# Attention in a decoder layer: where VectorE sums outputs and takes reciprocals, and where ScalarE applies the affine

**Profiler page.** How to read it: one execution, slowest core, us unless ns; L and a number is a source line. 1 busy time by engine, 2 the same in 40 slices (tenths; PEclk the granted TensorE clock), 3 DMA queues, 4 the chain that set the end, 5 groups by cost and what they waited for, 6 DMA issues and landing times. The chain is left out here.

```text
span 4104.7 us, 81919 instructions
## 1 busy us (share of the span) xinstructions
PE 3818.0 (93%) x25920; PEld 3390.3 (83%) x25920; DVE 2833.9 (69%) x5986; ACT 2749.2 (67%) x7632; POOL 2010.0 (49%) x2048
## 2 busy tenths in 40 slices
PE   5999999999999968999999999999859999999998
PEld 4888878887888857888888888888759999999997
DVE  4777877887788766777777777777635555555555
ACT  4777777777777754555555555555547777777776
POOL 5566556655655633555555555555433333333332
PEclk9999999999999989999999999999879999999999
DMA  3544454455445434454454454454421111111111
GB/s 106 113 106 92 104 120 98 92 113 117 92 96 118 108 91 124 107 133 117 107 133 116 107 129 120 108 128 119 100 78 62 50 50 50 50 55 50 61 50 45
DMA packets 146101, 391.60 MB, mean 95 GB/s; under 512 B 20084, under 2 KB 24820, under 8 KB 144244
## 3 DMA queue, kind: packets, MB, share of 16 engines
q1 hardware_dynamic: 146052, 390.99, 37.9%
HBM read 139.25 MB, written 50.86 MB: 46 GB/s over the span
## 5 line engine op out<-in xcount | busy, mean ns | idle before, releaser
L1654 ACT ACTIVATE e_diff<-e_diff,e_dcol 128x256 f32<-128x256 f32 x1024 | 508.5, 501 | 119.7 <-DVE e_diff L1704 119.3
L1704 DVE TENSOR_TENSOR e_diff<-e_recon_bank,e_xT 128x512 f32<-128x512 f32 x512 | 334.4, 687 | 359.6 <-PE e_recon_bank L1833 329.2
L1022 ACT ACTIVATE r_sT_hi<-r_scores 128x384 fp32r<-128x384 f32 x512 | 252.2, 493 | 470.6 <-DVE r_scores L1131 468.1
L1612 POOL TENSOR_TENSOR e_h_lo<-e_h,e_h_hi 128x256 fp32r<-128x256 f32 x256 | 192.9, 754 | 564.6 <-ACT e_h L1647 564.6
L367 ACT ACTIVATE a_prob<-a_scores,a_nmax 128x256 f32<-128x256 f32 x512 | 244.4, 477 | 305.8 <-DVE a_nmax L454 303.1
L1140 DVE TENSOR_TENSOR r_sT_lo<-r_scores,r_sT_hi 128x384 fp32r<-128x384 f32 x512 | 282.3, 551 | 163.3 <-ACT r_sT_hi L1022 163.2
L303 POOL TENSOR_TENSOR a_rstd<-a_var,a_power 128x16 f32<-128x16 f32 x128 | 386.5, 3020 | 10.0
L45 PE MATMUL a_proj<-a_w_hi,a_xt_hi 128*128 128x512 f32 x768 | 323.3, 421 | 68.7 <-DVE a_w_lo L554 32.3
L1131 DVE TENSOR_TENSOR r_scores<-r_scores,r_mtab 128x256 f32<-128x256 f32 x512 | 218.3, 426 | 184.6 <-PE r_scores L1295 184.4
L468 DVE TENSOR_TENSOR a_pT_lo<-a_probT,a_pT_hi 128x384 fp32r<-128x384 f32 x512 | 282.5, 552 | 79.5 <-ACT a_pT_hi L374 79.5
L45 PE MATMUL e_enc_bank<-e_xT_hi,e_enc_hi 128*128 128x256 f32 x1024 | 295.4, 289 | 25.1 <-POOL e_xT_lo L1607 19.6
(11 more groups left out here) (239 smaller groups left out, 14122.4 us busy)
## 6 DMA issues: line engine op xcount, KB each, us to landing
a_stack<-a_qkT SPq DMA_DIRECT2D x384, 256.0 KB, 5.1
r_stack<-r_qkT SPq DMA_DIRECT2D x384, 256.0 KB, 4.3
r_xbuf<-x SPq DMA_DIRECT2D x65, 512.0 KB, 6.8
a_xt_raw<-xT SPq DMA_DIRECT2D x33, 512.0 KB, 7.7
r_ct_raw<-ctxT SPq DMA_DIRECT2D x33, 512.0 KB, 4.7
a_xtok<-x SPq DMA_DIRECT2D x32, 512.0 KB, 8.1
x<-a_x_sb SPq DMA_DIRECT2D x32, 512.0 KB, 5.8
x<-r_xbuf SPq DMA_DIRECT2D x32, 512.0 KB, 3.0
```

The source lines that it names most:

```text
L1022: act.activation(sT_hi[:, k], SB[k][:, 0:3 * P], ACT.Copy).then_inc(s_shi, 1)
L1654: last = act.activation(diff[:, k, c * T:(c + 1) * T], diff[:, k, c * T:(c + 1) * T], ACT.Square, bias=dcol[:, at:at + 1], accum_out=sq[:, ...
L1704: dve.tensor_tensor(diff[:, k], RB[k][:], xT[:, par, 2 * k:2 * k + 2].rearrange("p c t -> p (c t)"), ALU.subtract).then_inc(s_diff, 1)
```

**Starting point.**

| what | value |
|---|---|
| median of 3 runs | 4105.74 us (4104.71 to 4106.15) |
| the profiled execution: its time, its span | 4106.53 us, 4104.7 us |
| busy over the span: TensorE, VectorE, ScalarE, GpSimd | 3818.0, 2833.9, 2749.2, 2010.0 us |
| attention, 50 to 1500 us: TensorE busy | 1346.14 of 1450 us |
| attention, 50 to 1500 us: VectorE, ScalarE, GpSimd busy | 1143.93, 1106.25, 848.14 us |
| granted TensorE clock in that stretch | 0.99 |

**Computes.**

```python
k = (x @ Wk.T).reshape(b, t, h, s)
q = (x @ Wq.T).reshape(b, t, h, s)
v = (x @ Wv.T).reshape(b, t, h, s)
k = _ln(k, kln_w, kln_b)
q = _ln(q, qln_w, qln_b)
dot = jnp.einsum('bqhs,bkhs->bhqk', q, k) * scalefactor
dot = jnp.where(causal, -jnp.inf, dot)
attn = jax.nn.softmax(dot, axis=-1)
out = jnp.einsum('bhqk,bkhs->bqhs', attn, v).reshape(b, t, e)
return out @ Wu.T
...
x = _layernorm(x + _L0_attn_ref(x, ...), axis=-1)
```

**Modification.** VectorE's `out_sum` leaves the start of odd slots and goes behind `prob_lo` of the even slot before, that in which ScalarE copies the same bank's low rows. The reciprocals and their widening move from the end of slot 1 to slot 0, ahead of that slot's sum. On ScalarE the affine of a turned q or k stands between a projection's copy and its square (both occur in slot 6 only), and so also ahead of the value copy (both in slot 8).

```diff
-        SUM_SLOTS = {7: 0, 9: 1, 11: 2, 13: 3, 15: 4, 1: 5, 3: 6, 5: 7}
...
                 act.activation(qkn[:, g], PB[g % 2][:], ACT.Copy).then_inc(s_raw, 1)
+
+            def square(hj, par, g):
+                n = 2 * hj + par
                 act.wait_ge(s_raw, 4 * n + g + 1)
                 act.activation(PB[g % 2][:], PB[g % 2][:], ACT.Square, scale=float(S) ** -0.5).then_inc(s_sq, 1)
...
                         if s in QK_SLOTS:
                             raw(*n, QK_SLOTS.index(s))
+                        if s in TURN_SLOTS:
+                            affine(*n, TURN_SLOTS.index(s))
+                        if s in QK_SLOTS:
+                            square(*n, QK_SLOTS.index(s))
                         if s in V_SLOTS:
                             value_hi(*n, V_SLOTS.index(s))
-                        if s in TURN_SLOTS:
-                            affine(*n, TURN_SLOTS.index(s))
...
             for g in range(4):
                 raw(0, 0, g)
+                square(0, 0, g)
...
                     if prev and s - 1 in U_SLOTS:
                         residual(*before(hj, par), U_SLOTS.index(s - 1))
-                    if s in SUM_SLOTS and (prev or s > 5) and (here or s <= 5):
-                        out_sum(*((hj, par) if s > 5 else before(hj, par)), SUM_SLOTS[s])
                     if prev and s - 1 in R_SLOTS:
                         normalise(*before(hj, par), R_SLOTS.index(s - 1))
                     if here:
                         row_max(16 * (2 * hj + par) + s, s % 4)
                     if (prev or s >= 3) and (here or s < 3):
                         prob_lo(earlier(hj, par, s, 3)[0], (s - 3) % 2)
-                    if prev and s == 1:
+                    if prev and s == 0:
                         reciprocals(*before(hj, par))
                         widen(*before(hj, par))
+                    if s in OUT_SLOTS and (prev or s > 5) and (here or s <= 5):
+                        out_sum(*((hj, par) if s > 5 else before(hj, par)), OUT_SLOTS[s])
```

**Predicted.** The prediction took attention to be bound by a VectorE-ScalarE loop that TensorE follows. Losses of 2.6 less 1.03 give about 1.6 us per batch, times about 30 batches 48 us, taken as 44: 4150 us, range 4105 to 4176.

**Effect.** Change in run time: +2.0%.

The changed kernel took 4186.11 us (median of 4 runs, 4182.01 to 4189.42), beside 4105.37 us for the kernel before: a ratio of 1.0196, 95% interval 1.0183 to 1.021. It is 80.7 us slower, where 44 us were forecast, and lies above the range of 4105 to 4176 us.

What follows compares the result with a forecast made beforehand.

Steps and rivals of the forecast that it cites:

- the closed loop that sets attention's time: Attention: row maximum, exponentials, low rows, sum, next row maximum; VectorE waits 185.9 us for low rows, TensorE follows.
- reciprocal and widening in slot 0: Slot 0: reciprocal (0.34 us) and widening copy (0.69 us) fill the sum's 1.13 us wait; about 1.03 us gained per batch.
- sum of slot 12: idle for the low rows: Slot 12: the gap was full before, so the early sum's wait loses 1.13 us per batch.
- sum of slot 14: idle for the low rows: Slot 14: idle was 0.24 us before, so the early sum's 1.13 us wait loses 0.89 us per batch.
- sum of slot 10: idle for the low rows: Slot 10: the residual had filled the gap down to 0.53 us; about 0.6 us lost per batch.
- this reorder would end waits of 0.2 and 0.7 us per batch: Affine ahead of square and value copy ends these TensorE waits; little gain, as TensorE follows and ScalarE's total stays.
- a sum behind `prob_lo` meets a wait for the low rows: End of even slots: the sum waits 1.13 us, because its low rows follow the same slot's exponentials.
- the sums of slots 2, 4, 6 and 8 change nothing: Slots 2, 4, 6 and 8: no other VectorE work lay in the gap before, so no gain or loss.
- the loop has slack in slots 10 to 15: Rival: TensorE sets the time there, losses vanish, 1 to 1.5 us gained per batch, 4070 us; faster by over 0.2%: 0.14.
- the loss is the idle times of VectorE and nothing else: Attention: no work removed, only waits filled or opened count; 2.6 us lost less 1.03 gained, about 1.6 us per batch.
- the residual behind its sum holds up TensorE's turn in slot 11: Slot 11: the residual, now after its sum, also delays TensorE's turn; no size given.

**Why the direction was right and the size too small.**

**The main cause.** Three of the sums that moved, those of slots 10, 12 and 14, now make VectorE stand idle until ScalarE has copied the low rows, where before other VectorE work lay in that time; VectorE and ScalarE form the closed loop that sets attention's time. With only these three sums put back to the odd slots the changed kernel took 4073.66 us, 0.9917 of the time before (0.9901 to 0.9934), instead of 4186.11 us: they are worth 112 us, of which the idle times themselves make up 83 us, a VectorE instruction that collides with one of GpSimd's about 15 us, and TensorE's low clock about 15 us. The rest of the change, put together, is a gain of 33 us.

**Part by part.** The time from 4106.5 us (before) to 4186.1 us is bridged by differences between measured kernels:

| part | forecast, us | measured, us |
|---|---|---|
| reciprocal and widening in slot 0 (with the affine and the early sums of slots 0, 2, 4, 6 and 8) | -32 | -32.8 |
| sum of slot 12: idle for the low rows | +35 | +36.5 |
| sum of slot 12: VectorE's layer norm step beside GpSimd's subtraction | not seen | +15.0 |
| sum of slot 14: idle for the low rows | +28 | +28.3 |
| sum of slot 10: idle for the low rows | +19 | +18.0 |
| sum of slot 10: TensorE's low clock | not seen | +14.7 |
| all | +49 | +79.7 |

The forecast column is the per-batch term of the forecast (1.03, 1.13, 0.89, 0.6 us) times 31 batches. The forecast itself took 44 us where its terms come to 48 or 49, and gave no reason. The changed kernel was measured beside runs of the kernel before with a median of 4105.4 us, hence 79.7 and not 80.7. The 36.5 is 51.5 less the 15.0 of the step, which was measured in a kernel where the sum of slot 14 was early too.

The traces bear the split out. In the middle of attention one batch follows the other after 45.18 us in the kernel before, 44.15 with the three sums put back, 45.73 with that of slot 12 alone early, 46.61 with that of slot 14 early too, and 47.21 with all three early and TensorE kept busy in its new idle time. The steps are -1.03, +1.58, +0.88 and +0.60 us; in the 1.58, VectorE's wait for the low rows grew by 1.07 us and its layer norm step by 0.54.

**The steps that held.** That VectorE and ScalarE form a loop that TensorE follows: reordering ScalarE's affine alone took 7.6 us from TensorE's waits and the kernel stayed the same (1.0003, 0.9993 to 1.0012). That this reorder would end waits of 0.2 and 0.7 us per batch did not hold: it took about 0.26 us from them. That a sum behind `prob_lo` meets a wait for the low rows: the changed kernel shows 1.13, 0.86 and 1.13 us in slots 10, 12 and 14 (1.06 in slot 12 with the clock at 1.00), where 1.13 was forecast for each. That the sums of slots 2, 4, 6 and 8 change nothing: their waits are 1.13, 0.86, 0.86 and 1.13 us before and after. That the reciprocal and the widening vanish in such a wait in slot 0: the sum there has no idle left. That "the loop has slack in slots 10 to 15", the named way to a faster kernel, is not so: every idle time opened there came back in the kernel's time.

**The step that failed: that the loss is the idle times of VectorE and nothing else.** The forecast added idle times and kept every instruction at its old length and TensorE at its old clock. Moving a sum also shifts what runs beside what, and how long TensorE stands idle. The runs showed two more terms, 15.0 and 14.7 us.

- VectorE's last step of the layer norm (a 128x512 fp32 operation within SBUF) now begins when GpSimd subtracts the last quarter of x, and takes 1.09 us in place of 0.54. In the kernel with the sum of slot 10 put back and those of slots 12 and 14 early, GpSimd's split was moved one slot ahead: the step took 0.54 us again and the kernel went from 4153.44 to 4138.44 us. The Trainium skill, "SBUF — State Buffer", section "SBUF: two separate sides", says that VectorE and GpSimd share one pair of SBUF ports, which a VectorE instruction takes if it runs in a two-port mode or has two inputs in SBUF, and that the one that starts first holds the pair for its whole instruction while the other is blocked. The trace agrees as far as VectorE's step is 0.55 us longer with a GpSimd operation of 0.74 us beside it. But in the records VectorE's step starts 0.07 us before GpSimd's operation and is still the one that grew; which of the two held what, no run here shows.
- The forecast did say that the residual behind its sum holds up TensorE's turn in slot 11, but gave it no price. TensorE stands idle for 2.1 us there, and after 22 of 30 such turns its granted clock is about 0.5, that is 1.2 GHz, for some 3.5 us. With 14 transposes of a 128x128 tile in that idle time the clock stayed at 1.00 and the kernel took 4171.4 us, 14.7 us less, though the turn came no earlier by it. The changed kernel's own trace says the same: a batch takes 47.1 to 47.3 us where the clock stayed, as with the transposes (47.2), and 47.8 to 48.1 us where it fell. At half clock for 3.5 us TensorE loses, by estimate, about 1.7 us; only 0.7 to 0.8 us of it reach the end of the batch. ScalarE's waits for turned probabilities between 200 and 1500 us show part of it: 72.3 us in the changed kernel, 39.0 with the transposes, 7.5 before. That the rest is hidden because TensorE had time in hand is argued, not shown.

With these two (29.7 us) taken off, the changed kernel would have taken 4156 us, and 4150 was forecast. The range missed because the two together are more than the 26 us between the forecast and its upper end, 4176.

**What to carry to other kernels.**

In a fixed order of two engines that hand work to each other, an instruction that waits for the other engine belongs behind all the work that is ready; moved to the front of that work it costs its whole wait, in each place anew, so price each place by what lay in the gap before (here slot 0 gained and slots 10, 12 and 14 lost, from one and the same edit). After that sum, look at what the shift sets side by side: long VectorE and GpSimd operations within SBUF, and any idle time of TensorE that grows to about 2 us, as here. A change that mixes places of gain and of loss is worth splitting: here the part that is left without the three sums is 0.8% faster than the kernel before.

**What the hardware showed beyond the forecast.**

After idle times of 2.07 to 2.16 us between long busy stretches TensorE dropped from 2.4 to 1.2 GHz in 22 of 30 batches, and in the other 8 it did not: the same idle time, in the same place, has both outcomes. The idle times of 0.94 and 0.82 us in the kernel before left it at 1.00. A VectorE operation of 128x512 fp32 within SBUF took 1.09 us, twice its 0.54, beside a GpSimd subtraction, while VectorE operations with an operand in PSUM kept their lengths (the subtraction of the low probabilities took 0.54 to 0.56 us in every kernel, with GpSimd at work beside it or not).
